# Halving the column-sum tiles and computing K's 16-column tail in f32

## The chip, the cores and the metric

The kernel runs on the eight cores of one Trainium2 chip. Every core runs the same program on its own share of the rows. The metric is the device time of the slowest core in microseconds.

## What is computed

A sequence of 8192 tokens with width 2048 goes through attention (16 heads of 128) and a feed-forward block with Hadamard transforms and quantized weights, each followed by a residual sum and layer norm.

```python
q = heads(x @ wq + bq);  k = heads(x @ wk + bk);  v = heads(x @ wv + bv)
scores = (q @ k.T) / sqrt(128) * mask      # mask: i % 10 == 0 and i <= j < i + 10, else 0
ctx = softmax(scores) @ v                  # masked scores are 0, not -inf
x = layernorm(x + ctx @ wo + bo)
h = relu(hbitlinear(x, w_up)) ** 2         # fwht, 8-bit rows, ternary weights
x = layernorm(x + hbitlinear(h, w_down))
```

Since masked scores count as zero, every row of the softmax also spreads weight over all tokens. That part needs only the sum of x over all 8192 tokens: the column sum.

## The kernel before

Each core owns T = 1040 token rows, of which B = 104 (every tenth) have a query with live scores. The order of every engine's work is the order in which the helper `E` is called; `wait` lists semaphore values, and a value of `None` means whatever that counter has reached at this point of the program. So `(c_te, None)` waits for all TensorE work written so far. Loads go to the queue named: `sync` (SP) or `gpsimd` (POOL).

Split of x (L480 to L496). Sixteen blocks of 128 x 1040 of x, features on partitions, are loaded on the POOL queue into two buffers, cast to bf16 by ScalarE (`xh`, L487), and the remainder is formed by VectorE (`xl`, L490).

Column sum (`colsum_step`, L500). x_full has 64 row blocks of 128. A tile is half a row block, 128 x 1024 f32 (512 KB), in one of two buffers `cx`; two f32 matmuls of 512 columns with a column of ones add it into a PSUM bank each. The load of a tile waits for the matmuls of the tile two before it. There are 128 tiles.

Head loop (L529), 16 times:

1. `colsum_step(4)`.
2. Load of the head's wq on SP; cast L538; remainder L541. Loads from head 2 on wait for all VectorE work so far.
3. Q pass: 48 bf16 matmuls of 104 columns (L556, L559, L561), bias L563, evacuation L568.
4. Load of wk into the same buffer; cast L578; remainder L581.
5. `colsum_step(2)`.
6. K pass, 16 steps over the width: for each column group of TG = (512, 512, 16) three bf16 matmuls, high x high (L597), high x low (L601) and low x high (L604); bias L607; evacuation L615.
7. Scores: ten windows, one matmul (L628) and one copy (L636) each, one after the other.
8. `emit_w1` eight times: a 128 x 1024 block of a feed-forward weight is loaded on SP (each load waits for all VectorE work so far), and its absolute sum is taken (L417, L426).

After the loop `colsum_step(128)` does the tiles that are left, 32 of them. The matmul of L649 waits for all TensorE work, and so for these. Then comes the epilogue of the softmax on VectorE (L730 to L781), on three blocks of 2048 columns at once, and the transposes into `ekm`, in between which the feed-forward weights are made ternary (`emit_w2`). V, the output product, layer norm and the feed-forward block follow.

Of the kernel before, what the change touches and what calls it, by code (L numbers as in the profile page):

```python
# [9 lines left out]
F32 = mybir.dt.float32  # L10
# [7 lines left out]
NH = 16  # L18
# [218 lines left out]
def build_program(debug=0, phases=99):  # L237
# [60 lines left out]
    with stk:  # L298
# [67 lines left out]
        onesr = AR.alloc(T, F32)  # L366
        qb127 = AR.alloc(16, F32)
        sconst = AR.alloc(16, F32)
        eps_q = AR.alloc(16, F32)
        cscr = AR.alloc(4 * 512, F32)  # L370
# [12 lines left out]
        E("vector", lambda ve: ve.memset(onesr[:, :], 1.0), inc=[c_ve])  # L383
        E("vector", lambda ve: ve.memset(qb127[:, :], 127.0), inc=[c_ve])
        E("vector", lambda ve: ve.memset(sconst[:, :], float(S)), inc=[c_ve])
        E("vector", lambda ve: ve.memset(eps_q[:, :], 1e-5), inc=[c_ve])
        consts_ve = c_ve.val
# [81 lines left out]
        wsl_l = [AR.alloc(NCH * 128, BF16) for _ in range(2)]  # L469
        kf = [AR.alloc(T, F32) for _ in range(2)]  # L470
        qc = AR.alloc(NH * B, F32)
        swide = AR.alloc(3 * NH * 128, F32)
        cx = [AR.alloc(D // 2, F32) for _ in range(2)]
        csum = AR.alloc(D, F32)
# [5 lines left out]
        for blk in range(16):  # L480
            par = blk % 2
            w = [(c_ve, xsp[blk - 2])] if blk >= 2 else ()
            vc, vv = ld(xload[par][:, :],
                        xfm[blk * 128:(blk + 1) * 128, :],
                        q="gpsimd", wait=w, stream=f"xl{par}")
            sl = slice(blk * T, (blk + 1) * T)
            E("scalar", lambda se, sl=sl, par=par: se.activation(  # L487
                xh[:, sl], xload[par][:, :], ACT.Copy),
              wait=[(vc, vv)], inc=[c_se])
            E("vector", lambda ve, sl=sl, par=par: ve.scalar_tensor_tensor(  # L490
                xl[:, sl], xload[par][:, :], 1.0, xh[:, sl], AX.bypass,
                AX.subtract),
              wait=[(c_se, None)], inc=[c_ve])
            xsp.append(c_ve.val)
# [5 lines left out]
        def colsum_step(n):  # L500
            for _ in range(n):
                tt = cs["tt"]
                if tt >= 128:
                    return
                cs["tt"] += 1
                par = tt % 2
                rb, hb = tt // 2, tt % 2
                w = [(c_te, cs["incs"][tt - 2])] if tt >= 2 else ()
                vc, vv = ld(cx[par][:, :],
                            x_full[rb * 128:(rb + 1) * 128,  # L510
                                   hb * 1024:(hb + 1) * 1024],
                            q="gpsimd", wait=w, stream=f"cs{par}")
                for ns in range(2):
                    E("tensor", lambda te, par=par, ns=ns, tt=tt, hb=hb:
                      te.matmul(  # L515
                          pb[2 * hb + ns][0:1, 0:512], onesc[:, 0:1],
                          cx[par][:, ns * 512:(ns + 1) * 512],
                          start=(tt < 2), stop=(tt >= 126)),
                      wait=([(vc, vv), (c_ve, consts_ve)] if ns == 0
                            else ()),  # L520
                      inc=([c_te] if ns == 1 else []))
                cs["incs"].append(c_te.val)
# [6 lines left out]
        for h in range(NH):  # L529
            par = h % 2  # L530
            colsum_step(4)
            vqc, vqv = ld(wsl_f[par][:, :]
                          .rearrange("p (c m) -> p c m", m=128),
                          wqt[h].rearrange("(c p) m -> c p m", p=128)
                          .transpose([1, 0, 2]),
                          wait=([(c_ve, None)] if h >= 2 else ()),
                          stream=f"ws{par}")
# [48 lines left out]

            colsum_step(2)
            first_w = [(c_ve, wk_split), (c_se, max(kev)),
                       (c_ve, scev[par])]
            for kk in range(NCH):  # L590
                swh = wsl_h[par][:, kk * 128:(kk + 1) * 128]
                swl = wsl_l[par][:, kk * 128:(kk + 1) * 128]
                for gi, (g0, gn) in enumerate(TG):
                    mh = xh[:, kk * T + g0: kk * T + g0 + gn]
# [9 lines left out]
                      te.matmul(pb[4 + gi][:, 0:gn], sw, m, start=False,  # L604
                                stop=False))
            for gi, (g0, gn) in enumerate(TG):
                E("tensor", lambda te, h=h, g0=g0, gn=gn, gi=gi: te.matmul(  # L607
                    pb[4 + gi][:, 0:gn], biasr[32:33, h * 128:(h + 1) * 128],
                    onesr[32:33, g0:g0 + gn], start=False, stop=True),
                  inc=([c_te] if gi == 2 else []))  # L610
# [32 lines left out]
            for wi_ in range(8 * h, 8 * h + 8):  # L643
                emit_w1(wi_)
        colsum_step(128)
        scores_done = c_ve.val
# [62 lines left out]
        ep_cse = AR.alloc(NWB3 * NH, F32)  # L709
        ep_t = AR.alloc(NWB3 * NH * 128, F32)  # L710
        ekm = AR.alloc(NW * NH * RPW, F32)
        stg = AR.alloc(128, F32)
# [3 lines left out]
        def view4(ap_t):  # L716
            return ap_t[:, :].rearrange("p (bh k) -> p bh k", k=128)

        def m_bc(ap_tile):
            base = ap_tile[:, 0:NWB3 * NH]  # L720
            return AP(base.tensor, base.offset,
                      [list(base.ap[0]), list(base.ap[1]), [0, 128]])

        def msk_bc(ap_tile):
# [42 lines left out]
        a_ve = c_ve.val  # L767
        E("vector", lambda ve: ve.tensor_tensor(
            view4(ep_t), m_bc(ep_em),
            AP(mask01_s.tensor, mask01_s.offset,  # L770
               [list(mask01_s.ap[0]), [0, NWB3 * NH], [1, 128]]),
            AX.mult),
          wait=[(c_se, e_se)], inc=[c_ve])
        E("vector", lambda ve: ve.tensor_tensor(
            swide[:, :], swide[:, :], ep_t[:, :], AX.subtract),
          wait=[(c_ve, None)], inc=[c_ve])
        E("vector", lambda ve: ve.tensor_tensor(
            view4(swide), view4(swide), m_bc(ep_dinv), AX.mult),
          wait=[(c_ve, None)], inc=[c_ve])
        epp_ve = c_ve.val  # L780
# [29 lines left out]
        for h in range(NH):  # L810
            for wdx in range(NW):
# [14 lines left out]
                else:  # L826
# [10 lines left out]
                E("vector", lambda ve, h=h, wdx=wdx, bk=bk: ve.tensor_copy(  # L837
                    ekm[:, (wdx * NH + h) * RPW:
                        (wdx * NH + h) * RPW + RPW],
                    pb[bk][0:128, 0:RPW]),  # L840
# [9 lines left out]
        for buf in (ep_m, ep_em, ep_den, ep_dinv, ep_t, stg):  # L850
            AR.free(buf)
        dstore("d_ekm", ekm[:, :], wait=[(c_ve, ekm_ve)])
        if phases <= 2:
# [9 lines left out]
        NWB = 5  # L863
        shrow = AR.alloc(512, F32)
        csumT = AR.alloc(16, F32)
# [29 lines left out]
        for bi, (w0, nwn) in enumerate(((0, 4), (4, 4), (8, 2))):  # L895
            for wi in range(nwn):
# [6 lines left out]
                for cc in range(NCH):  # L903
# [3 lines left out]
                          xwin[0][:, cc * 128:(cc + 1) * 128],  # L907
                          ekm[:, wdx * NH * RPW:(wdx + 1) * NH * RPW],
                          start=True, stop=True),
# [176 lines left out]

        for buf in (ustg, ekm, a16t, cset, csumT, svbT,
                    wvb[0], wvb[1], ctxc, biasr):
            AR.free(buf)
# [632 lines left out]
```

How the kernel before makes its waits and increments, by code:

```python
            def body(eng):  # L80
                for fn, waits, incs, incn in steps:
                    for c, v in waits:
                        if v > 0:
                            eng.wait_ge(c.sem, v)
                    inst = fn(eng)
                    if inst is not None:
                        for c in incs:
                            inst.then_inc(c.sem, incn)
```

## Time and profile before

| | us |
|---|---|
| median of 2 runs | 8184.21 |
| lowest and highest | 8176.9, 8191.52 |
| profiled execution | 8208.88 |
| its slowest core's span (core 5) | 8207.4 |
| shortest span of a core | 8135.1 |

| engine | busy us | share of the span |
|---|---|---|
| PE (matmul) | 3059.6 | 37% |
| PEld (weight load) | 1449.9 | 18% |
| DVE (VectorE) | 2290.9 | 28% |
| ACT (ScalarE) | 595.7 | 7% |
| POOL (GpSimd) | 168.6 | 2% |

The durations below come from the profiled execution, so a sum of them is made against 8208.88 and then shifted to the median. Matmuls are pipelined: the time from one start to the next is what a matmul costs in a row of them, and it is shorter than the duration recorded. An f32 matmul leaves two records and two weight loads.

### The profile page before, as it was taken

To read this page: it belongs to the slowest core of one execution; us is meant where nothing else is said; L and a number is where in the kernel's file an instruction comes from. 1 tells how busy PE (TensorE), PEld (TensorE's weight loads), DVE (VectorE), ACT (ScalarE), POOL (GpSimd) and SP (SyncE) were. 2 spreads that over 40 slices of the span, in tenths; PEclk is the share of its full clock that TensorE was granted. 3 is DMA by queue.
4 is the path that set the end of the run, shared out by engine and by line. 5 is a ranking of instruction groups with operands and counts; after the bars stand their busy time and mean duration, and the time that the engine had idled before them with its cause. 6 is when DMAs were issued, how large, how long until landed. Compare 5 with 4: busy or idle time off the path is not lost.

```text
span 8207.4 us, 43049 instructions; the slowest of 8 cores (8135.1 to 8207.4 us)
## 1 busy us (share of the span) xinstructions
PE 3059.6 (37%) x11765; PEld 1449.9 (18%) x11765; DVE 2290.9 (28%) x2814; ACT 595.7 (7%) x1255; POOL 168.6 (2%) x325
## 2 busy tenths in 40 slices
PE   3554455444000003655557322132241322421662
PEld 1221122210000001334511011021120211210330
DVE  2111111112333332010001455614407144166005
ACT  1000000000000000000010111101111101011000
POOL 0000000000000000000000000000000000000000
PEclk8666566667555555755575555555565555655885
DMA  3222222222233331211212000021120211201222
GB/s 122 81 74 87 84 78 78 84 92 97 79 92 96 100 96 56 75 51 69 82 57 92 37 26 26 21 59 23 34 59 5 59 29 28 62 8 31 68 46 73
DMA packets 482881, 516.89 MB, mean 63 GB/s; under 512 B 379341, under 2 KB 380045, under 8 KB 466079
## 3 DMA queue, kind: packets, MB, share of 16 engines
q1 hardware_dynamic: 443580, 358.05, 15.3%
q0 software_dynamic: 39072, 156.10, 6.1%
q8 instruction: 106, 1.74, 0.1%
q14 instruction: 123, 1.01, 0.0%
HBM read 443.48 MB, written 69.47 MB: 62 GB/s over the span
## 4 chain that ended last, share of the span: by engine, by line
PE 33%; DMA 30%; DVE 25%; issue 7%; ACT 3%; DVEq 1%; SPq 0%; ACTq 0%; POOLq 0%; POOL 0%
DMA arenab<-wup_int 7%; DMA arena<-wupT 7%; DMA arena<-wdownT 6%; PE pb L1444 6%; DVE arena L1262 5%; PE pb L939 3%; PE pb L1635 3%; DMA arena<-wv 3%; DVE arena L1259 3%; DVE arenab L451 2%; DVE arena L446 2%; DVE arena L417 2%; DVE arena L1503 2%; PE pb L905 2%; PE pb L1485 2%
## 5 line engine op out<-in xcount | busy, mean ns | idle before, releaser
L1444 PE MATMUL pb<-arenab 128*128 128x256 bf16 (+1 forms) x2048 | 457.9, 415 | 618.7 <-DMA arenab<-wup_int 618.7
L1262 DVE TENSOR_TENSOR arena<-arena 128x2048 f32<-128x2048 f32 (+3 forms) x126 | 423.0, 3357 | 22.5 <-DVE arena L1259 22.5
L515 PE MATMUL pb<-arena 128*1 128x512 f32 x512 | 352.4, 844 | 203.9 <-DMA arena<-x_full 190.8
L1444 PEld LDWEIGHTS pb<-arenab 128*128 128x128 bf16 x2048 | 281.5, 142 | 794.3 <-issue 672.4
L1576 PE MATMUL pb<-arena 128*128 128x128 f32 x288 | 84.6, 408 | 901.1 <-DVE arena L1268 897.5
L828 PE MATMUL pb<-arena 11*128 11x11 f32 x128 | 27.9, 247 | 938.4 <-DVE arena L837 935.1
L939 PE MATMUL pb<-arena 128*128 128x44 f32 (+1 forms) x1536 | 284.6, 364 | 164.1 <-DMA arena<-wv 164.1
L446 DVE TENSOR_TENSOR arena<-arena 128x1024 f32<-128x1024 f32 x128 | 156.9, 1226 | 658.0 <-DMA arena<-wupT 343.6
L556 PE MATMUL pb<-arenab 128*128 128x104 bf16 x256 | 93.8, 366 | 662.0 <-DVE arenab L541 662.0
L1635 PE MATMUL pb<-arenab 128*128 128x512 bf16 (+1 forms) x1536 | 274.1, 334 | 135.3 <-DMA arenab<-wdn_int 119.9
L417 DVE TENSOR_REDUCE arena<-arena 128x1 f32<-128x1024 f32 x128 | 156.2, 1220 | 574.2 <-DMA arena<-wupT 287.5
L939 PEld LDWEIGHTS pb<-arena 128*128 128x128 f32 x1536 | 279.2, 285 | 182.9 <-issue 182.9
L1457 DVE TENSOR_TENSOR arena<-arena 128x256 f32<-128x256 f32 (+1 forms) x128 | 55.0, 430 | 915.3 <-ACT arena L1453 915.3
L601 PE MATMUL pb<-arenab 128*128 128x512 bf16 (+1 forms) x768 | 245.4, 320 | 0.0
L1259 DVE TENSOR_SCALAR arena<-arena 128x2048 f32<-128x2048 f32 (+3 forms) x126 | 221.6, 1759 | 23.1 <-DVE arena L1262 19.9
L597 PE MATMUL pb<-arenab 128*128 128x512 bf16 (+1 forms) x768 | 223.3, 320 | 0.4 <-issue 0.4
L604 PE MATMUL pb<-arenab 128*128 128x512 bf16 (+1 forms) x768 | 217.5, 320 | 0.0
L1576 PEld LDWEIGHTS pb<-arena 128*128 128x128 f32 x288 | 49.4, 171 | 938.2 <-issue 928.5
L636 DVE COPY arena<-pb 11x128 f32<-11x128 f32 (+1 forms) x160 | 43.6, 273 | 602.6 <-PE pb L628 602.6
L1503 DVE TENSOR_TENSOR arena<-arena 128x512 f32<-128x512 f32 (+1 forms) x216 | 149.2, 691 | 222.9 <-ACT arena L1497 199.5
L905 PE MATMUL pb<-arena 128*128 128x176 f32 x320 | 147.9, 566 | 160.1 <-DVE arena L914 100.5
L1392 PE MATMUL pb<-arena 128*128 128x128 f32 x144 | 36.8, 432 | 445.2 <-DVE arena L1268 445.1
(190 smaller groups left out, 3816.0 us busy)
## 6 DMA issues: line engine op xcount, KB each, us to landing
arena<-x_full POOLq DMA_DIRECT2D x128, 512.0 KB, 4.4
arenab<-wup_int SPq DMA_DIRECT2D x128, 512.0 KB, 4.3
arena<-wupT SPq DMA_DIRECT2D x96, 512.0 KB, 3.9
arena<-wdownT SPq DMA_DIRECT2D x96, 512.0 KB, 3.8
arena<-wv SPq DMA_DIRECT2D x48, 1024.0 KB, 4.9
arena<-xtm POOLq DMA_DIRECT2D x17, 1024.0 KB, 5.3
wup_int<-arenab SPq DMA_DIRECT2D x64, 256.0 KB, 2.9
arena<-wupT POOLq DMA_DIRECT2D x32, 512.0 KB, 4.7
```

The source lines that it names most:

```text
L417: E("vector", lambda ve, par=par: ve.tensor_reduce(wabs[:, 8:9], wblk[par][:, :], AXL.X, AX.add, apply_absolute_value=True), wait=[(vc, vv ...
L446: ve.tensor_tensor(t1[:, :], wblk[par][:, :], thr_bc, AX.is_gt),
L515: te.matmul(pb[2 * hb + ns][0:1, 0:512], onesc[:, 0:1], cx[par][:, ns * 512:(ns + 1) * 512], start=(tt < 2), stop=(tt >= 126)),
L597: kk=kk: te.matmul(pb[4 + gi][:, 0:gn], sw, m, start=(kk == 0), stop=False),
L601: te.matmul(pb[4 + gi][:, 0:gn], sw, m, start=False, stop=False))
L905: te.matmul(pb[bank][:, 0:NH * RPW], xwin[0][:, cc * 128:(cc + 1) * 128], ekm[:, wdx * NH * RPW:(wdx + 1) * NH * RPW], start=True, stop=True),
L939: par=par, nwn=nwn: te.matmul(pb[hb][:, hc:hc + nwn * RPW], wvb[par][:, h * 128:(h + 1) * 128], gbl[cc][:, h * nwn * RPW:(h + 1) * nwn * RPW],
L1259: E("vector", lambda ve, k=k: ve.tensor_scalar(t_ap, w_ap, k, -k, AX.is_ge, AX.mult), wait=[(c_ve, None)], inc=[c_ve])
L1262: E("vector", lambda ve: ve.tensor_tensor(w_ap, w_ap, t_ap, AX.add), wait=[(c_ve, None)], inc=[c_ve])
L1444: o4=o4, n4=n4: te.matmul(pb[b][:, 0:n4], wsl[par][:, kk * 128:(kk + 1) * 128], xqfm[:, kk * T + o4: kk * T + o4 + n4], start=(kk == 0), s ...
L1503: E("vector", lambda ve: ve.tensor_tensor(dst[0:rn, :], srca[0:rn, :], srcb[0:rn, :], op), wait=(w or ()), inc=[c_ve])
L1635: g0=g0, gn=gn: te.matmul(pb[b][:, 0:gn], wsl_d[par][:, fc * 128:(fc + 1) * 128], hqfm[:, fc * T + g0: fc * T + g0 + gn], start=(fc == 0), ...
```

## The change

- Column sum: a tile is a quarter of a row block, 128 x 512 f32 (256 KB), with one matmul. 256 tiles take the place of 128, still in two buffers. The calls become `colsum_step(8)`, `(4)` and `(256)`, so each covers the same part of x_full.
- K's 16-column group: the three bf16 matmuls a step become one f32 matmul of the unsplit weights `wsl_f` with an unsplit copy of x's last 16 columns, `xtailf`, which ScalarE makes in the split of x.
- Since TensorE now reads `wsl_f`, the load of wq waits from head 2 on for all TensorE work so far too, which is written after this head's `colsum_step(8)`.
- Epilogue: three VectorE operations over three blocks become three for each block, in a smaller scratch tile.
- `ekm` is ten tiles, one a window, instead of one; two constant tiles that nothing read, and their memsets, go; `shrow` is smaller; a debug store, not built in the timed program, is written otherwise.

```diff
@@ -468,9 +464,10 @@
+        xtailf = AR.alloc(NCH * 16, F32)
...
-        cx = [AR.alloc(D // 2, F32) for _ in range(2)]
+        cx = [AR.alloc(512, F32) for _ in range(2)]
@@ -487,6 +484,10 @@
             E("scalar", lambda se, sl=sl, par=par: se.activation(
                 xh[:, sl], xload[par][:, :], ACT.Copy),
               wait=[(vc, vv)], inc=[c_se])
+            E("scalar", lambda se, blk=blk, par=par: se.activation(
+                xtailf[:, blk * 16:(blk + 1) * 16],
+                xload[par][:, 1024:1040], ACT.Copy),
+              wait=[(vc, vv)], inc=[c_se])
@@ -500,25 +501,23 @@
-                if tt >= 128:
+                if tt >= 256:
...
-                rb, hb = tt // 2, tt % 2
+                rb, qb = tt // 4, tt % 4
                 w = [(c_te, cs["incs"][tt - 2])] if tt >= 2 else ()
                 vc, vv = ld(cx[par][:, :],
                             x_full[rb * 128:(rb + 1) * 128,
-                                   hb * 1024:(hb + 1) * 1024],
+                                   qb * 512:(qb + 1) * 512],
                             q="gpsimd", wait=w, stream=f"cs{par}")
-                for ns in range(2):
-                    E("tensor", lambda te, par=par, ns=ns, tt=tt, hb=hb:
-                      te.matmul(
-                          pb[2 * hb + ns][0:1, 0:512], onesc[:, 0:1],
-                          cx[par][:, ns * 512:(ns + 1) * 512],
-                          start=(tt < 2), stop=(tt >= 126)),
...
+                E("tensor", lambda te, par=par, tt=tt, qb=qb:
+                  te.matmul(
+                      pb[qb][0:1, 0:512], onesc[:, 0:1],
+                      cx[par][:, 0:512],
+                      start=(tt < 4), stop=(tt >= 252)),
+                  wait=[(vc, vv), (c_ve, consts_ve)],
+                  inc=[c_te])
@@ -528,12 +527,13 @@
-            colsum_step(4)
+            colsum_step(8)
...
-                          wait=([(c_ve, None)] if h >= 2 else ()),
+                          wait=([(c_ve, None), (c_te, None)]
+                                if h >= 2 else ()),
@@ -584,13 +584,13 @@
-            colsum_step(2)
+            colsum_step(4)
...
-                for gi, (g0, gn) in enumerate(TG):
+                for gi, (g0, gn) in enumerate(TG[0:2]):
@@ -603,6 +603,12 @@
+                E("tensor", lambda te, kk=kk, par=par: te.matmul(
+                    pb[6][:, 0:16],
+                    wsl_f[par][:, kk * 128:(kk + 1) * 128],
+                    xtailf[:, kk * 16:(kk + 1) * 16],
+                    start=(kk == 0), stop=False),
+                  wait=([(c_se, xsplit_se)] if kk == 0 else ()))
@@ -642,7 +648,7 @@
-        colsum_step(128)
+        colsum_step(256)
@@ -765,18 +771,30 @@
+        for wb_ in range(NWB3):
...
+            E("vector", lambda ve, emb=emb: ve.tensor_tensor(
+                ep_t[:, :].rearrange("p (h k) -> p h k", k=128),
+                emb,
+                mask01_s[:, :].rearrange("p (h k) -> p h k", k=128),
+                AX.mult),
+              wait=[(c_se, e_se), (c_ve, None)], inc=[c_ve])
+            E("vector", lambda ve, wb_=wb_: ve.tensor_tensor(
+                swide[:, wb_ * 2048:(wb_ + 1) * 2048],
+                swide[:, wb_ * 2048:(wb_ + 1) * 2048],
+                ep_t[:, :], AX.subtract),
+              wait=[(c_ve, None)], inc=[c_ve])
...
```

## Rows read from the trace of the kernel before

**Rows 1.** The page, part 1: busy us, share of the span, instructions.

```profile
PE 3059.6 (37%) x11765; PEld 1449.9 (18%) x11765; DVE 2290.9 (28%) x2814; ACT 595.7 (7%) x1255; POOL 168.6 (2%) x325
```

**Rows 2.** The chain that ended last, head 4: start us, us, what.

```profile
543.36 6.16 DMA arena<-wqt
...
564.36 5.71 PE pb L515 x8
```

**Rows 3.** Timeline, blocks before head 15's Q: start, us, engine, line [idle before].

```profile
1762.26 42.07 SPq L330 DMA_DIRECT2D arena<-wdownT  x8
...
1774.18 1.22 DVE L417 TENSOR_REDUCE arena<-arena 128x1 f32<-128x1024 f32 x1 [6.21 <-DMA arena<-wdownT]
...
1775.47 1.88 PE L515 MATMUL pb<-arena 128*1 128x512 f32 x4 [1.39 <-DVE arena L417]
...
1785.72 1.22 DVE L417 TENSOR_REDUCE arena<-arena 128x1 f32<-128x1024 f32 x1 [3.46 <-DMA arena<-wdownT]
...
1809.25 0.71 SPq L330 DMA_DIRECT2D arena<-wqt  x1
```

**Rows 4.** Windows: stretch, length; busy of PE, PEld, DVE, ACT, POOL; clock; DMA share, GB/s.

```profile
564.30:568.50 4.20, 4.20 (x6) 0.59 (x6) 1.56 (x1) 2.17 (x2) 0.07 (x1) 0.50 0.00 0
570.00:592.00 22.00, 22.00 (x145) 10.61 (x144) 0.00 (x0) 0.00 (x0) 0.53 (x1) 1.00 0.15 49
1959.38:1999.07 39.69, 22.52 (x48) 3.34 (x49) 0.00 (x0) 0.00 (x0) 5.80 (x11) 1.00 0.47 157
1874.41:1927.00 52.59, 31.34 (x48) 4.34 (x46) 9.66 (x14) 0.00 (x0) 6.29 (x12) 0.79 0.57 183
1927.00:2001.00 74.00, 40.31 (x80) 5.99 (x80) 1.38 (x2) 0.00 (x0) 9.54 (x19) 0.95 0.43 140
...
3304.64:3308.40 3.76, 3.76 (x33) 3.64 (x32) 0.00 (x0) 0.00 (x0) 0.00 (x0) 1.00 0.00 0
```

**Rows 5.** Timeline, the column-sum burst between Q and K of head 4.

```profile
564.29 5.78 PE L515 MATMUL pb<-arena 128*1 128x512 f32 x8
...
567.66 0.13 PEld L515 LDWEIGHTS pb<-arena 128*1 128x1 f32 x1 [0.73 <-issue]
568.43 0.53 POOL L330 DMA_DIRECT2D arena<-x_full  x1 [58.62 <-PE pb L515]
```

**Rows 6.** Timeline, one tile's four records late in the stage.

```profile
1959.38 1.88 PE L515 MATMUL pb<-arena 128*1 128x512 f32 x4 [2.69 <-DMA arena<-x_full]
```

**Rows 7.** Records of L515, 541 to 657 us: duration ns min/median/max, first and last start.

```profile
L515 PE MATMUL pb<-arena x24: 589/1012/1061, 564.3 to 621.3; 128*1 128x512 f32 x24
```

**Rows 8.** DMA issues: what, queue, count, KB each, median us to landing.

```profile
arena<-x_full POOLq DMA_DIRECT2D x128, 512.0 KB, 4.4
...
wdn_int<-arenab SPq DMA_DIRECT2D x64, 256.0 KB, 2.1
...
arenab<-hq_park POOLq DMA_DIRECT2D x32, 260.0 KB, 3.7
```

**Rows 9.** Timeline, head 0: the Q pass's first matmul.

```profile
104.69 0.34 PE L556 MATMUL pb<-arenab 128*128 128x104 bf16 x1
```

**Rows 10.** Timeline, the last step of head 4's K pass.

```profile
591.65 0.38 PE L604 MATMUL pb<-arenab 128*128 128x512 bf16 x1
591.65 0.10 PEld L597 LDWEIGHTS pb<-arenab 128*128 128x128 bf16 x1
591.87 0.17 PE L597 MATMUL pb<-arenab 128*128 128x16 bf16 x1
...
591.90 0.17 PE L601 MATMUL pb<-arenab 128*128 128x16 bf16 x1
```

**Rows 11.** Timeline, the V product: f32 matmuls of 44 columns in a row.

```profile
3304.64 3.77 PE L939 MATMUL pb<-arena 128*128 128x44 f32 x32
```

**Rows 12.** Groups by form: line, engine, shapes, count, busy us, mean ns.

```profile
L615 ACT ACTIVATE arena<-pb 128x16 f32<-128x16 f32 x16 | 2.9, 183 | 1.5
```

**Rows 13.** Timeline, one of the epilogue's wide operations.

```profile
2049.16 6.56 DVE L774 TENSOR_TENSOR arena<-arena 128x6144 f32<-128x6144 f32 x1 [0.17 <-DVE arena L768]
```

More of the change, by code:

```diff
@@ L366, in build_program @@
         onesr = AR.alloc(T, F32)
-        qb127 = AR.alloc(16, F32)
         sconst = AR.alloc(16, F32)
-        eps_q = AR.alloc(16, F32)
         cscr = AR.alloc(4 * 512, F32)
@@ L383, in build_program @@
         E("vector", lambda ve: ve.memset(onesr[:, :], 1.0), inc=[c_ve])
-        E("vector", lambda ve: ve.memset(qb127[:, :], 127.0), inc=[c_ve])
         E("vector", lambda ve: ve.memset(sconst[:, :], float(S)), inc=[c_ve])
-        E("vector", lambda ve: ve.memset(eps_q[:, :], 1e-5), inc=[c_ve])
         consts_ve = c_ve.val
@@ L510, in colsum_step @@
                             x_full[rb * 128:(rb + 1) * 128,
-                                   hb * 1024:(hb + 1) * 1024],
+                                   qb * 512:(qb + 1) * 512],
                             q="gpsimd", wait=w, stream=f"cs{par}")
-                for ns in range(2):
-                    E("tensor", lambda te, par=par, ns=ns, tt=tt, hb=hb:
-                      te.matmul(
-                          pb[2 * hb + ns][0:1, 0:512], onesc[:, 0:1],
-                          cx[par][:, ns * 512:(ns + 1) * 512],
-                          start=(tt < 2), stop=(tt >= 126)),
-                      wait=([(vc, vv), (c_ve, consts_ve)] if ns == 0
-                            else ()),
-                      inc=([c_te] if ns == 1 else []))
+                E("tensor", lambda te, par=par, tt=tt, qb=qb:
[5 more added lines that the diff above has]
+                  inc=[c_te])
                 cs["incs"].append(c_te.val)
@@ L709, in build_program @@
         ep_cse = AR.alloc(NWB3 * NH, F32)
-        ep_t = AR.alloc(NWB3 * NH * 128, F32)
-        ekm = AR.alloc(NW * NH * RPW, F32)
+        ep_t = AR.alloc(NH * 128, F32)
+        ekml = [AR.alloc(NH * RPW, F32) for _ in range(NW)]
         stg = AR.alloc(128, F32)
@@ L767, in build_program, with ebc @@
         a_ve = c_ve.val
[L768 to L779, printed above, removed]
+        for wb_ in range(NWB3):
+            def ebc(tile, wb_=wb_):
+                base = tile[:, wb_ * NH:(wb_ + 1) * NH]
+                return AP(base.tensor, base.offset,
+                          [list(base.ap[0]), list(base.ap[1]), [0, 128]])
+            emb, dvb = ebc(ep_em), ebc(ep_dinv)
+            E("vector", lambda ve, emb=emb: ve.tensor_tensor(
[9 more added lines that the diff above has]
+              wait=[(c_ve, None)], inc=[c_ve])
+            E("vector", lambda ve, wb_=wb_, dvb=dvb: ve.tensor_tensor(
+                swide[:, wb_ * 2048:(wb_ + 1) * 2048]
+                .rearrange("p (h k) -> p h k", k=128),
+                swide[:, wb_ * 2048:(wb_ + 1) * 2048]
+                .rearrange("p (h k) -> p h k", k=128),
+                dvb, AX.mult),
+              wait=[(c_ve, None)], inc=[c_ve])
         epp_ve = c_ve.val
@@ L837, in build_program @@
                 E("vector", lambda ve, h=h, wdx=wdx, bk=bk: ve.tensor_copy(
-                    ekm[:, (wdx * NH + h) * RPW:
-                        (wdx * NH + h) * RPW + RPW],
+                    ekml[wdx][:, h * RPW:h * RPW + RPW],
                     pb[bk][0:128, 0:RPW]),
@@ L851, in build_program @@
             AR.free(buf)
-        dstore("d_ekm", ekm[:, :], wait=[(c_ve, ekm_ve)])
+        if debug and "d_ekm" in dbg:
+            for wdx in range(NW):
+                st(dbg["d_ekm"][:, wdx * NH * RPW:(wdx + 1) * NH * RPW],
+                   ekml[wdx][:, :], wait=[(c_ve, ekm_ve)])
+            dbar()
         if phases <= 2:
@@ L863, in build_program @@
         NWB = 5
-        shrow = AR.alloc(512, F32)
+        shrow = AR.alloc(128, F32)
         csumT = AR.alloc(16, F32)
@@ L907, in build_program @@
                           xwin[0][:, cc * 128:(cc + 1) * 128],
-                          ekm[:, wdx * NH * RPW:(wdx + 1) * NH * RPW],
+                          ekml[wdx][:, :],
                           start=True, stop=True),
@@ L1085, in build_program @@
         dstore("d_a", aprime[0:65, :], wait=[(c_ve, ap_ve)])
-        for buf in (ustg, ekm, a16t, cset, csumT, svbT,
-                    wvb[0], wvb[1], ctxc, biasr):
+        for buf in [ustg, a16t, cset, csumT, svbT,
+                    wvb[0], wvb[1], ctxc, biasr] + ekml:
             AR.free(buf)
```

## The prediction

> **What bounds the kernel now.** I read the per-core list and the page first. The slowest core spans 8207.4 us and no engine is full: PE is busy 37% of it [rows 1]. So what counts is which work stands on the chain that ends last, stage by stage. The change edits four places, all in the first 2070 us: the split of x, the loop over 16 heads with the column sum of x in it, the epilogue, and the layout of ekm.
>
> The chain of one head [rows 2] shows a strictly serial head: wq load, cast and split (L538, L541), the Q pass, eight records of the column sum (L515), the K pass, the scores, then eight weight blocks (L417), each waiting for its own load. The wq load of head 4 is issued at 543.36 and that of head 15 at 1809.25 [rows 2, 3]: 115.1 us a head. The reader should see two things. The column-sum burst between Q and K is on the chain. The burst before Q is not: in head 15 its last matmuls end at 1777.4, and the blocks hold back the wq load until 1809.25 [rows 3]. At the end of the stage the remaining tiles run alone, from 1927 to 2001 [rows 4].
>
> **How one tile is paid for.** A tile here is one 512 KB load on the POOL queue and two f32 matmuls, each recorded as two records. The eight records between Q and K take 5.78 us: 0.85 us apart (a weight load of 0.13 after 0.72 of idle; [rows 5]) at granted clock 0.50, which is 1.2 GHz [rows 4], and closer once it has risen. So a 512-column f32 matmul takes 1.70 us at 1.2 GHz; four records warm take 1.88 us with drain, so 0.85 us a matmul at 2.4 GHz [rows 6]. There are two buffers, and a buffer's next load is issued 0.57 us after its last record ends: tile 1's last record starts at 566.85 by that spacing, lasts 1.01 (the median of the records), and POOL issues at 568.43 [rows 5, 7].
>
> In the undisturbed end of the stage 48 records, 12 tiles, start between 1959.38 and 1999.07 [rows 4]: 3.31 us each, 6.62 per pair of buffers. In that stretch a DMA share of 0.47 moved 157 GB/s [rows 4], so all engines together would move 334 GB/s and 256 KB cost 0.79 us. Taking that and one warm matmul (0.85) off, a pair of the new 256 KB tiles takes 4.98 us, 2.49 us a tile. Half the bytes, but three quarters of the time. The old landing time implied is 6.62 - 1.71 - 0.25 - 0.73 = 3.9 us (0.25 from landing to the matmul, 0.73 from the stream's end to the issue), so I take 3.1 us for the new one. Bounds from rows: 2.1 us (256 KB writes) and 3.7 us (260 KB loads on the POOL queue, several in flight) [rows 8]. The Trainium skill, page "DMA: Bandwidth & Descriptors" (the cost fit for a transfer), states about 2.0 us fixed plus bytes at 436 GB/s. By that estimate the new tile lands in 2.6 us, and the two column-sum terms below would be some 24 us smaller together; the same fit gives 3.2 us for the old tile, where this trace implies 3.9 and lists a median of 4.4.
>
> **The change, part by part.**
>
> *Column-sum burst between Q and K (4 half tiles for 2 tiles).* Before, both tiles were already loaded. Now tiles 1 and 2 are, and tiles 3 and 4 must be fetched inside the burst. With 0 at the burst's start and the low clock: tile 1 runs 0 to 1.7, its last record ends at 1.87, the load for tile 3 is issued at 2.44, lands at 5.54, and tile 3 runs from 5.75 to 7.45. Tile 4 is issued at 4.15, lands at 7.25, runs 7.5 to 9.2. K is queued behind it on PE, so it starts at 9.2 instead of 5.7 [rows 2]. The wk cast and split run under the burst, and already before the chain went through L515 and not through them. That is +3.5 us; with 0.3 for heads where K then starts before the clock has risen I take +3.8 a head, **+61 us** for 16. Bounds: tile 3 and 4 warm and landing in 2.6 us, +2.2 a head, 35; landing in 3.7 us plus 1.7 us of clock, +5.8 a head, 93.
>
> *Burst before Q (8 for 4) and the new wait of the wq load.* 3.4 us for two loaded tiles and three pairs at 5.8 to 6.9 us make 21 to 24 us, under 47 us of weight blocks (1762.26 to 1809.25; [rows 3]). The wq load now also waits for this burst; it stands on SP behind the eight block loads, which end later, and only the head's own loads are queued behind it. Cost 0. If that cover were gone it would be the whole burst, 16 x 22 us. The same bytes disturb the block loads for longer but more gently. Beside the burst a reduce waited 6.21 us for its block, later 3.46 [rows 3]: 2.8 us for one load, some 3.5 for the two or three that overlap. I allow 1 us a head of gain, -16, and take 0.
>
> *Head 0* has no blocks over its burst: Q starts at 104.69, behind four tiles [rows 9]. New: first matmul near 85, then 3.4 plus three pairs of about 6.3, ending near 107.5. **+3**, 0 to 6.
>
> *The rest after the last head (64 half tiles for 32).* Before, 1874.41 to 2001.0, 126.6 us: 48 records (12 tiles) in the 52.6 us beside the blocks, 4.38 us each, then 80 records (20 tiles) in 74.0 us, 3.70 each [rows 4]. New pace beside the blocks: 2.49 plus half the old excess of 1.07, 3.03, so 17.4 tiles. The other 46.6 at 2.49 plus the old excess of 0.39 take 134 us: 187 us, +60. The excess may not all recur; I take **+58**. Bounds: 2.49 flat and quicker landings, +25; the clock at its lower level there, 0.43 us a tile more, +85. PE's matmuls fill 34% of a 2.49 us tile instead of 51%, so that clock is less sure than the 1.00 in [rows 4].
>
> *The 16-column tail of K.* Removed: 768 bf16 matmuls, spaced 27 ns in rows 10; three and the next start take 0.08 us. Added: 256 f32 matmuls of two records, each with its own 128 x 128 f32 weight load. The nearest rows with that load and few columns: 32 records in 3.77 us at clock 1.00, 0.118 us each [rows 11, 4]. The first load can run under the 512-column matmul before it, as L597's does (load and the matmul before it both at 591.65; [rows 10]); the second cannot, since its forerunner streams only 16 columns. So 0.118 + 0.03 against 0.08: +0.067 x 256 = **+17 us**. Bounds: 10, if the second is partly covered, and 40, if neither is (0.236). The Trainium skill, page "TensorE: Matmul & The Clock Gate" (What overlaps and what doesn't), says a weight load overlaps a running matmul only when it targets another row group. By that rule the first load would not be hidden either and the term would be 40 instead of 17; this trace speaks against it, with bf16 loads for all 128 rows that start with the matmul before them and a pitch of still 0.22 us.
>
> *Split of x.* One more ACT copy of 16 columns per block, which L490 waits for: 0.18 us by the 16-column evacuation [rows 12], on the chain once per pair of blocks. **+2**, 0 to 4.
>
> *Epilogue.* Three DVE operations of 6144 elements at 6.56 us become nine of 2048 [rows 13]. The elements are the same; six more gaps of 0.17 are 1.0, and I allow as much again for six more fixed parts. **+2**, 1 to 3.
>
> *At no cost:* two 16-column memsets gone, ekm as ten tiles (same writes and reads, no new wait), the debug store, which is not built.
>
> Sum: 61 + 3 + 58 + 17 + 2 + 2 = **+143 us**. The profiled execution took 8208.9 us, 24.7 above the median of 8184.2. So 8352 for one like it, and **8327** against the median.
>
> **Rivals.**
>
> *The clock falls out of step with K (slower by over 2%).* The K pass is 22.0 us at granted clock 1.00, because the burst ahead of it was unbroken and the clock rose after 4.2 us of it [rows 4]; the sparser Q pass did not raise it. Now PE idles some 2.4 us in the middle of the burst. If the rise must begin anew with K, K's first 4.2 us run at half speed: 2.1 us a head, +34, 8361. If all of K did, +350, 8677. It decides from 21 us, the way to 2%: 1.3 us a head. For: the gap is new. Against: tiles 3, 4 and K are nearly unbroken from 5.75 on, so the same 4.2 us end about when K starts.
>
> *Half tiles land as fast as the quickest rows say.* With 2.1 us the burst grows by 1.9 a head (30) and the rest by 26: +80, 8264.
>
> *The f32 weight loads lie fully bare.* +23 more: 8350, at the 2% line.
>
> *Hidden anyway, or a gain.* If the gentler column-sum traffic freed the block loads of their whole 3.5 us a head, -56: 8271. Faster by over 2% would need 307 us of gain from edits whose every sign is a cost.
>
> **How the numbers follow.** About 2% (164 us, 8348) is what a measurement can tell from no change. Forecast 0.37; clock 0.26, nearly all in its 8361 form; quick landings 0.20; bare loads 0.10; gain 0.07. Lower bounds add to 35 + 0 + 25 + 10 + 0 + 1 - 16 = +55, 8239; upper ones to 93 + 6 + 85 + 40 + 4 + 3 = +231, 8415, which holds the clock rival's first form and leaves out its second. Slower by over 2%: the clock rival (0.23), half of the bare loads, and the upper part of my own forecast (0.05), 0.33. Faster 0.03. Within 2%: 0.64.
>
> **What would show it.** L515 still 512 records; 256 x_full loads of 256 KB, about 3.1 us to land; between Q and K a PE gap of some 2.4 us and K starting about 9 us after the burst's start; head period 115.1 to about 120 us; K pass per 16 steps 1.1 us longer; the rest after the last block load about 130 us instead of 74. I would be wrong if K's first matmuls are spaced 0.43 us, if the wq load is held by PE, or if the half tiles land in about 2 us.

## The result, and the profile after

| | before | changed |
|---|---|---|
| median, us | 8178.48 (6 runs) | 8275.71 (7 runs) |
| lowest to highest | 8169.88 to 8191.52 | 8270.52 to 8300.11 |
| ratio to before, 95% interval | | 1.0124 (1.0109 to 1.0139) |
| profiled execution, longest span | 8207.4 | 8272.1 |

The changed kernel is 1.2% slower, 97 us between the medians. The forecast was 8327 us, 143 above a before of 8184, no change within 2%, and a range of 8239 to 8415 that holds the result. The direction and most terms stand; one term, taken as 0, measured -41 us.

Times below name stretches of the head loop. The starts of the records of each head were read from the trace on all eight cores, and the table gives means over the cores, summed over 16 heads. *Burst* is from the last L556 record of Q, which is two before Q's last, to the middle between the starts of K's first two records, *K pass* from there to the bias matmul, *blocks* from the last score matmul to the last block reduce (L417 before), *rest* from the last reduce of all to the last column-sum record, *first Q* the time at which head 0's Q pass starts.

| us | burst | K pass | blocks | rest | first Q |
|---|---|---|---|---|---|
| before | 116.2 | 354.6 | 761.8 | 69.4 | 100.6 |
| changed | 168.7 | 373.4 | 721.1 | 130.2 | 104.9 |
| difference | +52.5 | +18.8 | -40.7 | +60.8 | +4.3 |

Together +96 us. Taken strictly, from Q's last record to K's first, the burst is 108.5 and 159.9, and what is then missing stands in the K pass. Q pass, scores and the wq load moved by 2 us in sum, and everything after the column sum by -2.4, in spite of the epilogue's +2.0. That leaves 91 us, which is what the mean span of the eight cores moved by, 8166.6 to 8257.8. So the five columns are nearly the whole story, and the surprise is the third.

The burst between Q and K of the changed kernel (timeline, core 1; start, length, engine, line), to be held against [rows 5]:

```profile
582.50 3.57 PE L515 MATMUL pb<-arena 128*1 128x512 f32 x4
...
584.92 0.54 POOL L330 DMA_DIRECT2D arena<-x_full  x1 [48.13 <-PE pb L515]
...
586.63 0.54 POOL L330 DMA_DIRECT2D arena<-x_full  x1 [1.17 <-PE pb L515]
...
587.90 1.02 PE L515 MATMUL pb<-arena 128*1 128x512 f32 x2 [1.82 <-DVE arenab L581]
...
589.53 1.02 PE L515 MATMUL pb<-arena 128*1 128x512 f32 x2 [0.62 <-DMA arena<-x_full]
...
590.49 0.39 PE L597 MATMUL pb<-arenab 128*128 128x512 bf16 x1
```

Tiles 3 and 4 are fetched inside the burst, issued 2.42 and 4.13 us after its start and run at 5.40 and 7.03, and K starts at 7.99 instead of 5.7. The wait put down to L581 is one for the tile's load, issued at 584.92. This is one of the shortest bursts: over 16 heads and 8 cores K starts 7.98 to 10.61 us after the first tile, 9.02 in the mean, where before it was 5.80. Nor has the clock always risen by then. In 89 of these 128 heads K's first 512-column matmuls start over 0.33 us apart, as at the low clock, and not 0.22; that is 2.5 matmuls and 0.50 us a head in the mean. In the kernel before it happened in none.

The landing time (DMA issues of the changed kernel; to be held against [rows 8]):

```profile
arena<-x_full POOLq DMA_DIRECT2D x256, 256.0 KB, 2.9
```

And the stretch after the last block (windows, columns as in [rows 4]):

```profile
1959.00:2081.00 122.00, 77.97 (x90) 5.31 (x90) 0.00 (x0) 0.00 (x0) 23.60 (x44) 0.56 0.27 95
```

A half tile lands in 2.9 us where a whole one took 4.4. But the granted clock of the rest is 0.56, where it was 0.95 before [rows 4]. On the eight cores it is 0.56 to 0.62, and was 0.82 to 0.95. The chain that ended last alternates such pieces there (start us, us, what):

```profile
2069.90 1.88 PE pb L515 x2
2072.32 2.87 DMA arena<-x_full
2075.43 1.88 PE pb L515 x2
2077.86 2.73 DMA arena<-x_full
2080.82 1.88 PE pb L515 x2
```

Two records take 1.88 us here, as four did in [rows 6]. So a matmul runs at half the rate it had. A pair of tiles takes 5.4 to 5.5 us here, 2.7 a tile, where a whole tile took 3.3 to 3.7.

One step of the K pass (timeline), against [rows 10]:

```profile
591.58 0.38 PE L604 MATMUL pb<-arenab 128*128 128x512 bf16 x1
591.58 0.41 PEld L606 LDWEIGHTS pb<-arena 128*128 128x128 f32 x2
591.79 0.29 PE L606 MATMUL pb<-arena 128*128 128x16 f32 x2
591.82 0.18 PEld L597 LDWEIGHTS pb<-arenab 128*128 128x128 bf16 x1
591.93 0.38 PE L597 MATMUL pb<-arenab 128*128 128x512 bf16 x1
```

The f32 matmul costs 0.14 us from its start to the next, where the three bf16 ones cost 0.08. Its first weight load starts with the matmul before it and is hidden. That the second is not is an inference: 0.14 is one load of 0.118 and a little, not two [rows 11].

Last the blocks (timeline after the scores of the same head), against [rows 3]:

```profile
633.24 0.54 POOL L330 DMA_DIRECT2D arena<-x_full  x1 [1.17 <-PE pb L515]
633.89 1.22 DVE L413 TENSOR_REDUCE arena<-arena 128x1 f32<-128x1024 f32 x1 [4.24 <-DMA arena<-wupT]
...
639.96 1.22 DVE L413 TENSOR_REDUCE arena<-arena 128x1 f32<-128x1024 f32 x1 [4.52 <-DMA arena<-wupT]
...
645.98 1.22 DVE L413 TENSOR_REDUCE arena<-arena 128x1 f32<-128x1024 f32 x1 [4.46 <-DMA arena<-wupT]
```

Before, the second reduce waited 6.21 us for its block; here none of these waits over 4.52, though tile loads go on beside them. Sorted over all heads and cores by how many tile loads were issued from 2.5 us before to 1.8 us after a block load, the mean time from the block load's issue to its reduce is:

| tile loads beside it | 0 | 1 | 2 |
|---|---|---|---|
| before, 512 KB | 4.01 (751 blocks) | 5.18 (139) | 5.86 (134) |
| changed, 256 KB | 3.96 (532) | 4.23 (342) | 4.27 (150) |

The same bytes in all, but with two buffers a half tile beside a block goes with 0.3 us more and a whole one with 1.2. In r0_before and e9_layout_epilogue below, also with whole tiles, it is 0.94 and 1.25.

### The profile page after: what moved, and what is told of

Read it like the earlier page. It is cut to its first block, busy times and chain, and to the rows that moved or that the text cites. A ratio compares the mean times of both kernels' runs of the same rounds, so it can differ in the third digit from the quotient of the medians.

```text
span 8272.1 us, 43144 instructions; the slowest of 8 cores (8249.9 to 8272.1 us)
## 1 busy us (share of the span) xinstructions
PE 3122.0 (38%) x11509; PEld 1474.3 (18%) x11509; DVE 2291.6 (28%) x2818; ACT 599.8 (7%) x1271; POOL 238.3 (3%) x453
## 4 chain that ended last, share of the span: by engine, by line
PE 33%; DMA 30%; DVE 25%; issue 7%; ACT 3%; DVEq 1%; SPq 0%; ACTq 0%; POOLq 0%; POOL 0%
DMA arenab<-wup_int 7%; DMA arena<-wupT 7%; DMA arena<-wdownT 6%; PE pb L1465 6%; DVE arena L1283 5%; PE pb L960 3%; PE pb L1656 3%; DMA arena<-wv 3%; DVE arena L1280 3%; DVE arenab L447 2%; DVE arena L442 2%; DVE arena L413 2%; DVE arena L1524 2%; PE pb L926 2%; PE pb L1506 2%
## 5 line engine op out<-in xcount | busy, mean ns | idle before, releaser
L515 PE MATMUL pb<-arena 128*1 128x512 f32 x512 | 432.4, 972 | 325.3 <-DMA arena<-x_full 256.0
L1656 PE MATMUL pb<-arenab 128*128 128x512 bf16 (+1 forms) x1536 | 274.9, 335 | 138.1 <-DMA arenab<-wdn_int 120.3
L556 PE MATMUL pb<-arenab 128*128 128x104 bf16 x256 | 93.8, 366 | 539.5 <-DVE arenab L541 539.5
L601 PE MATMUL pb<-arenab 128*128 128x512 bf16 x512 | 199.1, 389 | 0.0
L597 PE MATMUL pb<-arenab 128*128 128x512 bf16 x512 | 199.0, 389 | 0.0
L604 PE MATMUL pb<-arenab 128*128 128x512 bf16 x512 | 198.0, 387 | 0.0
```

Of the source, the lines that this page charges most:

```text
L515: te.matmul(pb[qb][0:1, 0:512], onesc[:, 0:1], cx[par][:, 0:512], start=(tt < 4), stop=(tt >= 252)),
L597: kk=kk: te.matmul(pb[4 + gi][:, 0:gn], sw, m, start=(kk == 0), stop=False),
L601: te.matmul(pb[4 + gi][:, 0:gn], sw, m, start=False, stop=False))
L1656: g0=g0, gn=gn: te.matmul(pb[b][:, 0:gn], wsl_d[par][:, fc * 128:(fc + 1) * 128], hqfm[:, fc * T + g0: fc * T + g0 + gn], start=(fc == 0), ...
```

## The experiments

The theory after the result: the change has four effects, two losses from having half the bytes in flight in two buffers (burst, rest), one loss from the f32 weight loads, and one gain, because the lighter column-sum traffic disturbs the block loads, which come one after the other, less. The rival for the gain is that it came with other edits. The phases of all kernels, same measure as above (r0_before is the kernel before once more, for what repeats). Each ratio is to the kernel before as measured beside that run; its median moved between 8159.75 and 8178.48 us, so kernels of different rows are compared by their ratios:

| us | burst | K pass | blocks | rest | ratio to before, 95% interval |
|---|---|---|---|---|---|
| r0_before | 115.1 | 349.5 | 755.0 | 69.3 | 0.9997 (0.9973 to 1.0020) |
| e1_tiles_back | 115.8 | 368.9 | 775.3 | 70.5 | 1.0069 (1.0054 to 1.0083) |
| e2_tail_back | 169.3 | 356.3 | 721.7 | 133.1 | 1.0112 (1.0095 to 1.0129) |
| e3_four_buffers | 115.7 | 365.4 | 738.3 | 47.0 | 0.9970 (0.9958 to 0.9982) |
| e7_wq_wait | 166.0 | 371.9 | 716.5 | 129.4 | 1.0113 (1.0099 to 1.0127) |
| e4_deferred | 111.5 | 395.9 | 689.7 | 641.5 | 8700.36 us, one run |
| e5_before_moved | 111.7 | 380.4 | 801.3 | none | 1.0012 (0.9982 to 1.0041) |
| e6_four_moved | 111.6 | 380.2 | 785.3 | none | 0.9969 (0.9950 to 0.9988) |
| e9_layout_epilogue | 116.3 | 349.5 | 753.1 | 70.1 | 0.9986 (0.9963 to 1.0010) |
| e10_four_bf16 | 116.1 | 349.5 | 748.6 | 46.4 | 0.9943 (0.9922 to 0.9964) |
| e8_four_12_4 | 115.0 | 351.2 | 761.7 | none | 0.9886 (0.9859 to 0.9913) |
| e11_f32_tail_alone | 115.5 | 365.4 | 775.1 | 69.6 | 1.0062 (1.0048 to 1.0077) |

From one run to another the block phase of the kernel before moved by 7 us and its K pass by 5. Differences below that are within what repeats.

**The kernel before again (r0_before).** No edit.

> The kernel before, profiled beside the other kernels, as a yardstick for what one more run on this chip shows by itself: ratio 1.000 within 0.0015, block phase 762 us over 16 heads, rest after the last block reduce 69 us, K pass 22.2 us a head.

As expected, within 7 us of the first profile in each phase, and the ratio is 0.9997.

**Whole tiles with the f32 tail (e1_tiles_back).**

```diff
-        cx = [AR.alloc(512, F32) for _ in range(2)]
+        cx = [AR.alloc(D // 2, F32) for _ in range(2)]
-            colsum_step(8) ... colsum_step(4) ... colsum_step(256)
+            colsum_step(4) ... colsum_step(2) ... colsum_step(128)
...
-        xtailf = AR.alloc(NCH * 16, F32)
+        xtailb = AR.alloc(NCH * 32, BF16)
+        xtailf = xtailb.bitcast(F32)
```

> The changed kernel with the column-sum tiles of before (128 x 1024 f32, two buffers, 4 and 2 tiles a head), everything else as changed; xtailf lies in the bf16 arena, since the f32 one has no room for both. My theory: the f32 tail costs 17 us, the extra copy and the epilogue 2 each, so 8178 + 21 = 8199 us (ratio 1.0026), K pass 1.0 us a head longer than before, block phase (last scores to last block reduce) back at some 762 us over 16 heads. Rival: part of the 41 us that the block phase lost came with the other edits, then the block phase stays near 721 us and the time is 8160 us.

Burst, rest and blocks all go back, so it is the tile size, in two buffers, that made the two losses and the gain. The K pass keeps 14 to 19 us. But the kernel measured 52 us above before, where 21 were expected, and its block phase is 20 above the one in r0_before. That was a miss, taken up in the last experiment.

**Half tiles with the bf16 tail (e2_tail_back).**

```diff
-                for gi, (g0, gn) in enumerate(TG[0:2]):
+                for gi, (g0, gn) in enumerate(TG):
...
-                E("tensor", lambda te, kk=kk, par=par: te.matmul(pb[6][:, 0:16], wsl_f..., xtailf...
```

The copies into `xtailf` and the wait of the wq load on TensorE go with it.

> The changed kernel with K's 16-column group as three bf16 matmuls again (no xtailf, no wait of wq on TensorE), tiles halved. My theory: 19 us less than the changed kernel, 8257 us (ratio 1.0096), K pass back to 22.0 us a head where the clock is full, block phase at 721 us, rest after the last block reduce at 130 us. Rival (the clock falls out of step with K, so that the K pass lost more by the gap than by the f32 loads): K pass stays longer than before by over 0.5 us a head with the tail gone, and the time is above 8265.

The K pass loses 17 us and nothing else moves by more than 3, the block phase least of all: the gain there is not the tail's. The time fell by less than the 19 us expected: the ratio went from 1.0124 to 1.0112, 10 us, with intervals that overlap. 7 us of K pass over r0_before stay, 0.4 us a head. By itself that is at the edge of what repeats, but the starts of K's matmuls show where it is: in 82 of 128 heads the first of them are at the low clock, 0.46 us a head, and in r0_before in none. So the clock rival came true for a small part, about 7 us of its 34.

**Four buffers (e3_four_buffers).**

```diff
-        cx = [AR.alloc(512, F32) for _ in range(2)]
+        cx = [AR.alloc(512, F32) for _ in range(4)]
-                par = tt % 2
+                par = tt % 4
-                w = [(c_te, cs["incs"][tt - 2])] if tt >= 2 else ()
+                w = [(c_te, cs["incs"][tt - 4])] if tt >= 4 else ()
```

> The changed kernel with four buffers of 128 x 512 instead of two: as many bytes in flight as before the change, in pieces of half the size. Theory A (the number of buffers made the losses, the bytes in flight made the gain of the block phase): the burst between Q and K is back to 5.7 us, the rest after the last block falls from 130 to 70 us or less, the block phase goes back to some 760 us; 8195 us in all. Rival B (smaller pieces as such disturb the block loads less): burst and rest as in A, block phase stays at 721 us; 8155 us. Rival C (the cost is per load, not per buffer): burst and rest stay; 8270 us.

The burst is back to before and the rest is even 22 us shorter: both losses came from the number of buffers. K's first matmuls are at full clock again in all heads. The block phase lies between, 738, so part of the gain goes with the bytes in flight. The median is 8136.69, with the f32 tail in it 24 us under before (8161.18), and lower than each of the three expectations. By the ratios it is 1.5% under the changed kernel.

The blocks sorted as above show more. With four buffers a block load with one half tile beside it is used after 4.5 us, but with three or four beside it, up to the bytes of two whole tiles, after 5.6 us (and 5.8 to 6.0 in e10_four_bf16). Two whole tiles gave 5.7 to 5.9. So it is mostly the bytes beside a block load that delay it, and small pieces in two buffers helped because they were half the bytes.

**The new wait (e7_wq_wait).**

```diff
-                          wait=([(c_ve, None), (c_te, None)]
+                          wait=([(c_ve, None), (c_te, wsl_free[par])]
```

> The changed kernel, but the load of wq waits only for the K pass of two heads before, which is what last reads its buffer, and not for the column-sum burst of this head. My theory: the burst is over long before the blocks are, so the new wait costs nothing: 8276 us, same as changed. Rival: the wait costs 1 us a head or more, then 8260 or less.

1.0113 beside 1.0124 for the changed kernel, with intervals that overlap: the wait costs nothing that can be seen.

**No column sum in the head loop (e4_deferred).**

```diff
-            colsum_step(8)
-            colsum_step(4)
```

> The changed kernel with no column-sum tile inside the head loop; all 256 half tiles run after the last head. It measures the block phase without any column-sum load beside it. My theory (the loads beside it make the block phase longer): every block takes what undisturbed ones take now, 4.0 us from issue to its reduce, so 5.5 us a block and 44 us a head, 700 us over 16 heads, against 721 changed and 762 before. Rival (the gain of 41 us has another cause): the block phase stays at 721 us or more. Between the last Q record and the first K record some 6.3 us a head, the wk cast and split (10.5 changed, 7.3 before). All 256 tiles alone at 2.6 us each: 665 us, so 8700 us in all.

The undisturbed block phase is 690 us. So the column sum beside the blocks cost 65 to 72 us before, and 31 in the changed kernel: the gain of 41 is that difference. The kernel was timed once, but the phases are means over its eight cores. The burst, now only the wk cast and split, is merely 4 to 5 us shorter than before, but the K pass grew to 396. That was not expected.

**Whole tiles moved ahead of Q (e5_before_moved), half tiles in four buffers and with the bf16 tail moved too (e6_four_moved).**

```diff
-            colsum_step(4)          # ahead of Q
+            colsum_step(2 if h == 0 else 9)      # e5; in e6 4 and 17 half tiles
-            colsum_step(2)          # between Q and K
```

> The kernel before with its 512 KB tiles all placed ahead of the Q pass, 2 in head 0 and 9 in each of heads 1 to 14, none between Q and K and none after the last head. My theory (a tile under the blocks costs what it slows the block loads by, 1.2 to 1.9 us a collision): between Q and K 1 us a head less (-16), the rest after the last block -69, block phase up by 0.8 us for each of the 5 further tiles a head, +60: 8150 us, ratio 0.997. Rival (what a burst costs the blocks does not grow with its length, since later tiles meet block loads in step): block phase at 765, 8085 us.

> Half tiles with four buffers, all ahead of the Q pass (4 in head 0, 17 in each later one until 256 are done), none elsewhere; K's 16-column group in bf16 as before the change. My theory: between Q and K 1 us a head less than before, nothing after the last block (-69), block phase between 738 (four buffers, 8 a head) and 790, since a half tile costs a block load 0.3 to 0.6 us: 8090 us, ratio 0.990. Rival (the doubled column-sum traffic beside the blocks costs as much as it saves): block phase above 820 us, 8140 us or more.

The rest is gone in both and the block phase grows by 46 and 30 over r0_before. Both medians are above what was expected, because the K pass is 31 us longer. The K pass of e5_before_moved (core 6) shows why, in the timeline and the windows:

```profile
455.85 0.58 PE L596 MATMUL pb<-arenab 128*128 128x512 bf16 x1 [5.24 <-DVE arenab L581]
456.23 0.63 PE L600 MATMUL pb<-arenab 128*128 128x512 bf16 x1
456.65 0.63 PE L603 MATMUL pb<-arenab 128*128 128x512 bf16 x1
...
460.86 0.38 PE L596 MATMUL pb<-arenab 128*128 128x512 bf16 x1
461.08 0.38 PE L600 MATMUL pb<-arenab 128*128 128x512 bf16 x1
```

```profile
450.00:460.00 10.00, 4.76 (x15) 1.91 (x16) 2.29 (x1) 2.17 (x2) 0.00 (x0) 0.50 0.00 0
460.50:464.00 3.50, 3.50 (x25) 1.69 (x24) 0.00 (x0) 0.00 (x0) 0.00 (x0) 0.99 0.00 0
```

PE idles 5.24 us before K. K's matmuls then start 0.43 us apart at granted clock 0.50, and 0.22 apart once it has risen, 4.7 us in. The column-sum burst between Q and K, which looks like a cost of 5.7 us on the chain, hides the cast and split of wk and has the clock up when K starts: taking it away gains 0.2 us a head there and loses 1.9 (0.3 and 2.0 by the strict marks).

**Four buffers, bf16 tail (e10_four_bf16), and 13 + 4 tiles a head (e8_four_12_4).** The first is e3 with the edit of e2. The second adds:

```diff
-            colsum_step(8)
+            colsum_step(4 if h == 0 else 13)
```

> Half tiles in four buffers, placed as in the change (8 and 4 a head, the rest at the end), K's 16-column group in bf16. My theory: the run with four buffers and the f32 tail less 16 us of weight loads and 1 us of copies: ratio 0.995, K pass at 350 us over 16 heads instead of 365, all else as there (block phase 738, rest after the last block 47). Rival (the f32 tail's cost is covered elsewhere): ratio 0.997 as with it.

> As the one before, but 13 half tiles ahead of the Q pass in heads 1 to 15 (4 in head 0), 4 still between Q and K, so that almost nothing is left for the end. My theory: the burst between Q and K keeps the clock up for K (K pass 350 us against 380 where all tiles stood ahead of Q), the rest after the last block goes from 47 to 0, the block phase rises to some 765: ratio 0.9915. Rival (the K pass is slow in the kernels with moved tiles because of the traffic ahead of Q, not because nothing keeps PE busy before K): K pass near 380 here too, ratio 0.995.

The f32 tail is worth 16 us of K pass again (365.4 less 349.5). The medians are 8136.69 and 8126.72, or 24 and 38 us under the before beside each, 14 us apart; the block phase went the other way by 10. With the burst kept between Q and K the K pass is 351, and not 380, although the traffic ahead of Q is much heavier than before; so it is PE's idling, and not the traffic, that made K slow. The last column-sum record of the whole kernel now comes before the last blocks (records of the tile matmul; first and last start us at the end):

```profile
L510 PE MATMUL pb<-arena x512: 589/593/1061, 82.8 to 1750.9; 128*1 128x512 f32 x171
```

The median is 8076.82 us, ratio 0.9886: 1.1% under before and, by the ratios, 2.4% under the changed kernel. That is better than the 0.9915 expected. The expectation took 27 us more for the blocks, of which 13 came (748.6 to 761.7), and it overlooked head 0, whose Q pass starts at 86.5 us with four half tiles ahead of it and at 100.0 in e10_four_bf16 with eight.

**The small edits alone (e9_layout_epilogue), the f32 tail alone (e11_f32_tail_alone).** The first is before with the epilogue and ekm of the change, the second before with only the following and the copies into `xtailf`:

```diff
-                for gi, (g0, gn) in enumerate(TG):
+                for gi, (g0, gn) in enumerate(TG[0:2]):
...
+                E("tensor", ... pb[6][:, 0:16], wsl_f..., xtailf...
...
-                          wait=([(c_ve, None)] if h >= 2 else ()),
+                          wait=([(c_ve, None), (c_te, wsl_free[par])]
+                                if h >= 2 else ()),
```

> The kernel before with only the small edits of the change: epilogue in nine operations, ekm in ten tiles, the two memsets gone, and the addresses that follow from it. The run with tiles of before and the f32 tail came out 35 us slower than its parts explain, with a block phase of 775 us. Theory A (that excess belongs to the f32 tail, its copy or its wait): 8166 us here, ratio 1.0003, block phase 755 to 762. Theory B (it comes with the new addresses of the buffers): ratio 1.004 or more, block phase near 775.

> The kernel before with K's 16-column group in f32 and nothing else of the change: tiles of 512 KB, epilogue and ekm as before; the wq load waits for the K pass two heads back and not for this head's column-sum burst; xtailf lies in the bf16 arena. My theory (the tail costs its 16 us of weight loads and 1 to 3 us of copies, and the 35 us more in the run with tiles of before came from that kernel's wait, addresses or its own run): K pass 365 us over 16 heads against 350, block phase 755, 8184 us for a before of 8165, ratio 1.0024. Rival (an f32 tail with large tiles costs more than its weight loads): block phase near 775, ratio 1.006 or more.

The small edits cost nothing measurable. The f32 tail with whole tiles costs 0.6%, twice, in kernels that differ in wait, addresses and epilogue: 50 us, of which the K pass has 16. 20 are in the block phase, and there in one place. From the first reduce of a head to the second takes 8.5 and 8.6 us in e1 and e11, against 7.5 in r0_before and e9; all other gaps agree within 0.3. A block load with two tile loads beside it takes 6.7 and 6.8 us against 5.8. With half tiles the f32 tail has no such effect: 721 with it and 722 without in two buffers, 738 and 749 in four. In e1 some 10 more us lie behind the column sum (6187.5 us from there to the end in the mean of the cores, 6178.3 in r0_before), where the two profiles of the kernel before also differ by 12; e11 has none of them (6178.8). Why the second block is slower there stays open; the first two tile loads and block loads of a head start at the same times after the scores in e1, e11 and r0_before, to 0.1 us. The second block load then lands 1.0 us later, and the second tile load 0.7.

## Why the prediction was right, and where it was not

- *Burst between Q and K.* Forecast +3.5 us a head and 0.3 for the clock, +61. Measured: K starts 3.2 us later (9.02 after the burst's start against 5.80; forecast 9.2 against 5.7) and loses 0.5 to its first matmuls at the low clock, 60 in all. The mechanism is as told, to the issue times (2.42 and 4.07 us in the mean against 2.44 and 4.15). Tiles 3 and 4 landed a little faster, in 2.8 and 2.9 us against 3.1.
- *Ahead of Q, and the wait.* Cover 47 us against 22: right, shown by e7.
- *What the column sum does to the blocks.* This is the step that failed, though the forecast as a whole held. It said "the same bytes disturb the block loads for longer but more gently" and took 0, with -16 as the bound. Its own estimate was 3.5 us a head for whole tiles, of which at most 1 was allowed to go. The quiet phase of e4 puts it at 4.0 to 4.5 a head, and of this 2.5 went: -41. The rival "hidden anyway, or a gain" with -56 was nearer, and it had a chance of 0.07. With this term corrected the sum is 143 - 41 = 102, against 97 between the medians. The range held the result in spite of this step only because its other bounds were wide: the 41 us lie far beyond the 16 allowed for it.
- *The rest after the last head.* Forecast +58, measured from the last scores 121.8 to 176.2, +54. The near hit is luck, three misses that cancel. The clock there fell to 0.56, which the forecast had only in its upper bound (0.43 us a tile). Against it, tiles landed in 2.7 to 2.8 us instead of 3.1, and the extra 0.39 us a tile, taken over from before, did not come back. By the forecast's own sum a pair at the low clock takes 2.75 + 0.25 + 0.73 + 1.70 = 5.43 us, and 5.4 to 5.5 were measured. The forecast had called that clock less sure, and had priced it.
- *The f32 tail.* Forecast 17 from a pitch of 0.148 against 0.08; measured 0.14, and 16 in the K pass in e2, e3 against e10, and e11. The bound with neither load hidden was 40. The Trainium skill, "TensorE: Matmul & The Clock Gate" (What overlaps and what doesn't), says that a weight load overlaps a running matmul only when it targets another row group, and so sides with the 40. The trace does not: the rows above show the first load hidden.
- *Split of x, head 0, epilogue.* Forecast 2, 3 and 2; the first Q came 4.3 us later, and the epilogue's three operations of 20.2 us became nine of 22.2.
- *The clock rival.* It happened to a quarter: K's first matmuls at the low clock cost 0.5 us a head in this change, of which the forecast had 0.3 in its sum. Its full price was right: 2.1 us a head forecast, 1.9 measured where the burst is gone.

## What to carry to other kernels

Halving a tile with the number of buffers kept halves the bytes in flight. Where half the bytes do not land in half the time (here 2.9 us against 4.4), the loop then takes well over half the old time per tile. Here twice the buffers paid the halving back and more: ratio 0.9943 with the bf16 tail. A background stream is not free when the foreground is a serial chain of loads: price it by the foreground loads that have company, against those that have none. And before taking PE work off the chain, look at what runs behind it: if that work keeps the clock up for a long matmul pass, it may be worth its place.

## What the runs showed of the hardware that was not expected

- A 512 KB load with one other 512 KB load beside it took 1.2 us longer to its use (5.18 against 4.01), with a 256 KB load beside it only 0.3 (4.23 against 3.96; 4.5 in the kernels with four buffers). With four of 256 KB beside it (5.6 to 6.0) it took as long as with two of 512 KB (5.7 to 5.9).
- An f32 matmul of 16 columns with 128 x 128 weights costs 0.14 us behind a 512-column matmul at granted clock 1.00; 256 of them cost 16 us more than 768 bf16 ones.
- After 5.2 us of idling PE's granted clock was 0.50 and rose 4.7 us into unbroken 512-column matmuls. With tile matmuls two records long between waits for loads it was at 0.56 on average over 122 us (0.56 to 0.62 on the eight cores), with four records long at 0.95 (0.82 to 0.95).
- The Trainium skill, "DMA: Bandwidth & Descriptors" (the cost fit for a transfer), gives as an estimate 2.6 us for 256 KB and 3.2 for 512 KB. The undisturbed half tiles of e4 had a median of 2.7, near it, while the whole tiles of before implied 3.9 and landed in 3.7 to 4.0 (medians of the cores after the last block).
